# Moving query turns, last projections and cache-gather waits in a two-layer kernel

## The edit

Queries: PE turns them at the end of unit `at` 0 and not inside `at` 1; SP issues the next load directly behind that; ACT's copy waits for the scores of the pair before, since it overwrites their queries; DVE's low half goes ahead of the normalizations.

Gathers: each cache chunk has its own counting semaphore, and the new rows of a chunk wait for that chunk alone.

End: the projections of pairs 14 and 15 go behind the logits and the places of pair 15, with a second buffer for the last pair's outputs (`oT_last`). The total counts are formed with the last places. DVE rounds row numbers instead of POOL. The rows of the lists are worked out first (`rows_ready`), the experts of the tiles after them (`tiles_ready`); list loads of the first 22 tiles wait only for the entries of the first choice. Constants for this are made ahead of the loop. Buffers and semaphores are renamed accordingly.

```diff
         def gather_new(pool, q):
             for c, rows in enumerate(KCH[:NCH - 1]):
                 at = q * NCH + c
+                pool.wait_ge(cache_in[c], 16 * max(q + 1, 2))
+                pool.sem_inc(taken, 1)
                 pool.indirect_dma_start(kv_t[q % KVB][0:rows, c, :], None, kv_dram,
...
@@ SP, loop over pairs, inside "for at in (0, 2)" @@
+                        if at == 0 and p + 2 < PAIRS:
+                            sp.wait_ge(qT_ps, p + 2)
+                            load_q(p + 2)
                     if p >= 1:
                         store_y(p - 1)
-                    if p + 2 < PAIRS:
-                        sp.wait_ge(qT_ps, p + 2)
-                        load_q(p + 2)
                 store_y(PAIRS - 1)
-                sp.wait_ge(entry_stored, 32 * PAIRS)
-                sp.wait_ge(tiles_ready, 1)
+                sp.wait_ge(rows_ready, 1)
+                sp.wait_ge(entry_stored[0], 16 * PAIRS)
                 for i in range(ALL_TILES):
+                    if i == TILES:
+                        sp.wait_ge(entry_stored[1], 16 * PAIRS)
...
@@ PE, places @@
+                    if p == PAIRS - 1:
+                        for n, part in enumerate((ab, counts)):
+                            mm = pe.matmul(bk(5)[:, 4 * E:6 * E], ones_sq[:, :], part[:, :, :].rearrange("p a e -> p (a e)"),
+                                           start=(n == 0), stop=(n == 1))
...
@@ PE, loop over units @@
                     if n + 2 < UNITS:
                         score(n + 2)
-                    if at == 1 and p + 1 < PAIRS:
-                        if p >= 2:
-                            pe.wait_ge(y_ready, p - 1)
-                        turn_q(p + 1)
                     turn_p(2 * n)
...
                         values(n - 1)
+                    if at == 0 and p + 1 < PAIRS:
+                        if p >= 2:
+                            pe.wait_ge(y_ready, p - 1)
+                        turn_q(p + 1)
                     if at == 2 and p >= 1:
...
                         if p + 1 < PAIRS:
                             pe.wait_ge(qT_ready, 2 * p + 4)
-                        project_o(p - 1)
+                            project_o(p - 1)
                 values(UNITS - 1)
                 places(final - 1)
                 logits(final)
+                project_o(final - 1)
+                places(final)
+                pe.wait_ge(y_ready, final)
                 project_o(final)
-                places(final)
-                pe.wait_ge(entry_ready, PAIRS)
-                pe.matmul(bk(5)[:, 4 * E:6 * E], ones_sq[:, :], counts[:, :, :].rearrange("p a e -> p (a e)"),
-                          start=True, stop=True).then_inc(all_ps, 1)
...
@@ ACT @@
                 def qT_copy(p):
                     act.wait_ge(qT_ps, p + 1)
+                    if p >= 1:
+                        act.wait_ge(score_ps, 4 * p)
...
@@ DVE, loop over units @@
                         masked(2 * n + 5)
+                    if at == 1 and p + 1 < PAIRS:
+                        qT_copy(p + 1)
                     if n + 1 < UNITS:
                         normalize(2 * n + 2)
                         normalize(2 * n + 3)
-                    if at == 1 and p + 1 < PAIRS:
-                        qT_copy(p + 1)
...
@@ POOL, loop over sequences @@
                     gather_cache(pool, q)
                     gather_own(pool, q)
                     if p >= LISTED_BEHIND:
-                        if b == 0:
-                            round_entry(p - LISTED_BEHIND)
                         list_entry(p - LISTED_BEHIND, b)
-                    pool.wait_ge(kv_gathered[q % KVB], q // KVB * GATHERS + 16 * 3)
-                    pool.sem_inc(taken, 1)
                     gather_new(pool, q)
```

More of the change, by code:

```diff
@@ L320, in bass_adaln_ffn_kernel @@
         rinv = place("rinv", (P, 8))
+        upto_own = place("upto_own", (P, E, E))
+        step_base = place("step_base", (P, 2, E))
+        row_base = place("row_base", (P, 2, TILES))
+        octal = place("octal", (P, PACK))
         assert sbuf_map[0] <= weights_at
@@ L352, in bass_adaln_ffn_kernel @@
         passed = again("passed", "prob3", (P, 2, TILES, E))
+        oT_last = again("oT_last", "stage", (P, KT, 2, C))
         ROWS = 6
@@ L524, in bass_adaln_ffn_kernel @@
         taken = sem("taken")
+        cache_in = [sem(f"cache_in{c}") for c in range(2)]
         kv_gathered = [sem(f"kv_gathered{u}") for u in range(KVB)]
@@ L588, in bass_adaln_ffn_kernel @@
         entry_ready = sem("entry_ready")
-        entry_rounded = sem("entry_rounded")
-        entry_stored = sem("entry_stored")
+        entry_stored = [sem(f"entry_stored{a}") for a in range(2)]
         mask_ready = sem("mask_ready")
@@ L1764, in _ @@
                 make_mask(1)
+                dve.wait_ge(l1_consts, L1_CONSTS - 6)
+                dve.wait_ge(counts_zero, 1)
+                dve.tensor_copy(row_0[:, :, :], row_i[:, :, :]).then_inc(l1_consts, 1)
+                dve.tensor_copy(tile_no[:, :], tile_i[:, :]).then_inc(l1_consts, 1)
+                dve.tensor_scalar(row_base[:, 0, :], tile_i[:, :], float(P), None, ALU.mult).then_inc(l1_consts, 1)
+                dve.tensor_scalar(row_base[:, 1, :], tile_i[:, :], float(P), float(SECOND), ALU.mult, ALU.add).then_inc(l1_consts, 1)
+                dve.memset(step_base[:, :, :], float(REGION)).then_inc(l1_consts, 1)
+                dve.wait_ge(l1_consts, L1_CONSTS - 1)
+                dve.memset(step_base[:, 0, E - 1:E], 0.0).then_inc(l1_consts, 1)
+                for j in range(PACK):
+                    dve.memset(octal[:, j:j + 1], float(E ** j))
+                dve.wait_ge(l1_consts, L1_CONSTS)
                 qT_copy(0)
@@ L1836, in _ @@
                 tstep(dve.tensor_copy(filled[:, :, :], total_i[:, :, :]))
[L1837 to L1840 removed]
+                tstep(dve.tensor_tensor(upto[:, :, :, :], upto_own[:, :, :].unsqueeze(1).to_broadcast([P, 2, E, E]),
+                                        filled[:, :, :].unsqueeze(2).to_broadcast([P, 2, E, E]), ALU.mult),
+                      dve.scalar_tensor_tensor(out=row_step[:, :, :], in0=filled[:, :, :], scalar=-float(P), in1=step_base[:, :, :],
+                                               op0=ALU.mult, op1=ALU.add))
+                tstep(dve.tensor_reduce(last[:, :, :], upto[:, :, :, :], AX, ALU.add))
                 by_tile = [P, 2, TILES, E]
@@ L1853, in _ @@
-                tstep(dve.tensor_reduce(packs[:, :], packing[:, :, :], AX, ALU.add),
-                      dve.scalar_tensor_tensor(out=at_row[:, :, :], in0=tile_0[:, :, :], scalar=float(P), in1=at_row[:, :, :],
-                                               op0=ALU.mult, op1=ALU.add))
-                tstep(dve.tensor_copy(packs_i[:, :], packs[:, :]),
-                      dve.tensor_copy(at_row_i[:, :, :], at_row[:, :, :]))
-                dve.sem_inc(tiles_ready, 1)
+                tstep(dve.tensor_tensor(passed[:, :, :, :], ends[:, :, :, :], row_step[:, :, :].unsqueeze(2).to_broadcast(by_tile), ALU.mult))
@@ L1860, in low_rows @@
+                tstep(dve.tensor_reduce(packs[:, :], packing[:, :, :], AX, ALU.add))
+                dve.tensor_copy(packs_i[:, :], packs[:, :]).then_inc(tiles_ready, 1)
                 def low_rows(i):
```

94 lines of the change are left out of this document (41 added, 53 removed).

## The computation

```python
x = x + _L0_ffn_ref(_L0_cond_ref(x, subjects, weights), gate_w, up_w, down_w, ...)
# second layer: q, k, v of x; q and k normalized and rotated; 8 heads on 4 key/value groups;
# each token sees up to 256 cached keys and the 64 new ones of its sequence
o = softmax(q @ k.T * SCALE + mask) @ v;  y = o @ Wo.T
top_w, top_idx = top_k(clip(y @ gate_w.T, -50, 50), 2);  rw = softmax(top_w)
vals = einsum('tk,tks->ts', rw, (deltas * sigmoid(importance))[top_idx])
x = x + y @ W.T + segment_sum((y[:, cols] * vals).T, rows).T
```

## The kernel as it stood

| | |
|---|---|
| runs | 982.99, 985.54, 990.58 us, median 985.54 |
| profiled execution | 991.06 us, span from first to last instruction 989.5 us |
| mean granted PE clock of the span | 0.937 |
| busy: PE, DVE, ACT, POOL | 888.9 us (90%), 651.2 (66%), 382.9 (39%), 431.0 (44%) |
| chain that ended last, by engine | PE 50%, DVE 16%, DMA 14%, issue 8%, POOL 4%, ACT 4% |
| stretches | first layer to 440 us, attention loop 455 to 808, expert stage 827 to 976 |

### Its profile

How to read it: one execution, slowest core, us unless ns; L and a number is a source line. 1 busy time by engine, 2 the same in 40 slices (tenths; PEclk the granted TensorE clock), 3 DMA queues, 4 the chain that set the end, 5 groups by cost and what they waited for, 6 DMA issues and landing times.

```text
span 989.5 us, 15012 instructions
## 1 busy us (share of the span) xinstructions
PE 888.9 (90%) x4085; PEld 637.7 (64%) x4085; DVE 651.2 (66%) x1875; ACT 382.9 (39%) x869; POOL 431.0 (44%) x492
## 2 busy tenths in 40 slices
PE   5699998999899999967898999998999985999994
PEld 5688656874687478525566666665656654888773
DVE  5654589867886799495657767777766762444332
ACT  2522232224222332464545556766655530111110
POOL 3302334444344300005434665556565523666773
PEclk8599998999999999995879999999999996999998
DMA  8645454023302310544223344434333204743772
GB/s 230 239 127 197 159 198 138 1 49 81 92 1 46 120 43 1 173 147 118 77 60 93 76 115 104 113 104 128 102 97 90 61 23 130 223 148 87 126 114 31
DMA packets 66360, 105.44 MB, mean 107 GB/s; under 512 B 29811, under 2 KB 31107, under 8 KB 66158
## 3 DMA queue, kind: packets, MB, share of 16 engines
q0 software_dynamic: 30368, 50.69, 20.2%
q1 hardware_dynamic: 34974, 52.14, 17.0%
q10 hardware_dynamic: 944, 1.74, 0.6%
HBM read 91.63 MB, written 37.49 MB: 130 GB/s over the span
## 4 chain that ended last, share of the span: by engine, by line
PE 50%; DVE 16%; DMA 14%; issue 8%; POOL 4%; ACT 4%; SPq 2%; DVEq 0%; POOLq 0%; ACTq 0%
PE bank L799 14%; PE bank L810 8%; PE bank L948 6%; PE bank L933 6%; DMA mine<-list_dram 6%; PE bank L922 4%; PE bank L913 3%; PE bank L832 3%; DMA q_t<-q_dram 3%; POOL out_dram L2044 2%; DMA up_raw<-in_up_t 2%; DMA out_dram<-z_sb,mine 2%; PE bank L892 2%; PE bank L942 2%; DVE raw L1612 2%
## 5 line engine op out<-in xcount | busy, mean ns | idle before, releaser
L549 POOL DMA_INDIRECT kv_t<-kv_dram,own_new x64 | 68.9, 1076 | 179.3 <-DMA kv_dram<-kv_out 111.6
L933 PE MATMUL bank<-pT,kv_t 128*128 128x256 f32 (+1 forms) x384 | 115.6, 422 | 0.0
L832 PE MATMUL bank<-wqkv,x1T 128*128 128x512 f32 x256 | 112.1, 593 | 1.4 <-ACT x1T L1098 1.4
L1680 DVE CUSTOM_DVE_ANT_0 prob<-bank,mask 128x320 f32<-128x320 f32 x128 | 57.8, 487 | 71.8 <-PE bank L913 65.4
L1187 ACT ACTIVATE pT<-bank 128x384 f32<-128x384 f32 x128 | 55.8, 486 | 118.9 <-PE bank L922 118.3
L534 POOL DMA_INDIRECT kv_t<-in_kv_cache,own_cache x64 | 67.0, 1047 | 57.8 <-PE bank L933 39.3
L1086 ACT ACTIVATE silu<-bank,gs 128x512 f32<-128x512 f32 x44 | 30.2, 690 | 158.2 <-PE bank L799 158.2
L832 PEld LDWEIGHTS bank<-wqkv,x1T 128*128 128x128 f32 x256 | 47.7, 190 | 57.5 <-issue 57.5
L933 PEld LDWEIGHTS bank<-pT,kv_t 128*128 128x128 f32 (+1 forms) x384 | 64.1, 193 | 30.1 <-issue 22.2
L799 PE MATMUL bank<-hT_hi,gate_w 128*128 128x512 f32 x176 | 72.7, 413 | 6.9 <-DVE hdn L1523 5.3
L1256 ACT ACTIVATE zT_hi<-bank 128x512 fp32r<-128x512 f32 x44 | 26.3, 598 | 131.9 <-PE bank L1024 131.9
(11 more groups left out here) (313 smaller groups left out, 2005.2 us busy)
## 6 DMA issues: line engine op xcount, KB each, us to landing
table_dram<-wexp POOLq DMA_DIRECT2D x16, 512.0 KB, 2.9
xr<-in_x SPq DMA_DIRECT2D x4, 1024.0 KB, 6.8
yx_dram<-x SPq DMA_DIRECT2D x16, 256.0 KB, 2.3
q_dram<-q_out SPq DMA_DIRECT2D x16, 256.0 KB, 2.1
kv_dram<-kv_out SPq DMA_DIRECT2D x16, 256.0 KB, 2.3
early_stage<-table_dram SPq DMA_DIRECT2D x8, 512.0 KB, 8.1
q_t<-q_dram SPq DMA_DIRECT2D x16, 256.0 KB, 3.6
stage<-table_dram SPq DMA_DIRECT2D x16, 256.0 KB, 3.2
```

The source lines that it names most:

```text
L549: pool.indirect_dma_start(kv_t[q % KVB][0:rows, c, :], None, kv_dram, bass.IndirectOffsetOnAxis(own_new[0:rows, at:at + 1], 0), bounds_che ...
L832: mm = pe.matmul(bk(2 * (j % 2) + half), x1T[:, k, j * P:(j + 1) * P], wqkv[:, k, half * T:(half + 1) * T], start=(k == 0), stop=(k == KT ...
L933: mm = pe.matmul(bk(O_BANKS[q % 2])[:, gp * 2 * P:(gp + 1) * 2 * P], kv_t[q % KVB][0:rows, c, v:v + 2 * HD], pT[0:rows, n % 2, c, :, :].re ...
L1680: dve.tensor_tensor_reduce(prob[s % PROBS][:, :], bk(s % 2)[:, 0:KEYS], mask[:, s // 4 % 2, :], MASKED, MASKED, ALU.add, ALU.min, mx[:, s ...
```

## Expected

TensorE, busy 90% of the span, was taken as the bound, with VectorE's backlog holding each pair's first score. Queries 4.2 + gathers 10.0 + end 4.4 + setup 0.2 = 18.8 off 991.06 gave 972 us, by itself 966 to 980.

## On the chip

Run time went down by 1.0%.

The changed kernel took 974.94 us (median of 11 runs, 968.24 to 981.89), the kernel before 986.3 us in 11 runs beside it (979.19 to 996.0): ratio 0.9895, 95% interval 0.9865 to 0.9925. Timed again later it was 980.17 against 990.97, with the same ratio (0.9856 to 0.9934). The forecast was 972. The profiled execution took 974.22 us (span 972.6, mean granted clock 0.950).

A forecast was written before the change was run, and what follows sets the result against it.

The forecast's parts named there:

- Common pair worth 0: Attention loop: queries sooner gain 0 per common pair, as VectorE's backlog holds the next pair's first score near 712.7.
- rival (a): Loop: listed waits are the price, VectorE's backlog melts; 18.9 + 6 instead of 4.2, some 951 to 958 us; chance 0.10.
- the pause named: Sign in the new trace: 1.3 to 1.6 us pause at most pairs' first score, keys' low half ending just before.
- Query term 4.2: Loop, queries sooner: 1.4 us at 605, 0.85 at 776, 2 of 6 us of short half-clock spells; sum 4.2.
- Gather term 10.0: Stall at sequence 4: chunk gathers land 2.6 us sooner, 7.4 us of half clock behind it goes; together 10.0.
- the 7.4 us of clock: Cost of half clock from sequence 4's keys (490.26) to the score of 508.02: 17.76 us against 10.3 of work.
- the spread of the three runs: Whole runs of the kernel before: spread of 7.6 us, taken as the size of the 7.4 us half clock.
- End term 4.4: After the loop: 3.5 from the last projection, 1.9 from list rows, less 0.4 for placements and 0.6 for SP's queue.
- 1 us more as a bound: End: the first fetch also waits for the last store of y to land, bounding the loss at 1 us more.
- The setup's 0.2: End path: two casts leave it for constants' setup on VectorE in idle time before the loop; gain 0.2 us.
- The 18.8: Whole kernel: total gain in us, 4.2 + 10.0 + 4.4 + 0.2, taken off the profiled 991.06 us.
- Rival (c): Second unit of a pair: single pause of about 1.5 us drops TensorE to 1.2 GHz, 7.4 us per stretch; chance 0.07.

The follow-up runs named there:

- the gather part alone: Kernel before with only the gather change: a counting semaphore per cache chunk, new rows waiting for that chunk alone; 983.31 us, ratio 0.9961 (0.9917 to 1.0005).
- the end alone: Kernel before with only the end change (last projections behind the places, rounding on VectorE, list rows first); 987.95 us, ratio 0.9984 (0.9935 to 1.0033).
- a kernel of this family: Changed kernel with VectorE's deferred expert work in the third unit and the keys' low half ahead of the normalizations; 997.38 us, ratio 1.0094 to before.
- the two kernels with a pause at the list places: Changed kernel with keys' low half ahead of normalizations, 981.71 us; the same plus VectorE's expert work in the third unit, 997.38 us.

## Review

### Why the prediction was right, and where only in sum

- **Common pair worth 0: right.** It took 20.99 us in the mean before and 21.01 after. The reading of a gapless VectorE was right, rival (a) was wrong, and the pause named (1.3 to 1.6 us, the keys' low half ending just before it) stands at 1.24 to 1.32 in eleven pairs. I had missed that the turning would take 0.13 us more in its new place and the values 0.16, which use up what the waits gave.
- **Query term 4.2: the mechanism was not mine.** At equal clock the part is worth 0.9 us. Alone it made runs some 6 us faster, mostly through 12 us less half-clock time (standard error 4); I had priced the spells in the loop at 2 us, and in the profiled loop there were four short spells after against three before. Why queries turned sooner go with less half-clock time stays open: the two waits of a pair became one, but I ran nothing that splits the same idleness in one way and the other.
- **Gather term 10.0: right in the trace, too high over the runs.** The stall fell from 3.36 to 1.45 us (1.45 or less in nine executions; I had said 0.8, below 1.2, so the profiled one missed that mark), TensorE resuming 3.8 us after the issue of the last part instead of the 2.8 I took; keys to score 10.14 us where 17.76 less 7.4 gave 10.4; the stretch -9.26. But the 7.4 us of clock do not show over whole runs: alone the part is worth 4 to 5 us, and on top of the other two 0.6 by the ratios, 3 at equal clock. The failed step is taking what one execution won back at this place for the gain of all runs. Whether other runs of the kernel before lacked that half clock, or whether it turns up elsewhere once it is gone here (30.7 us in the loop of the gather part alone against 10.2), stays open. Nor is this stretch alone the source of the spread of the three runs, as I took it: with the gather part alone the runs still went from 978.74 to 989.77 us.
- **End term 4.4: 3.5, the projection alone.** The list rows end 3.34 us after the last entry row (I said 3.4), but that entry row comes 7.03 us after the last logits and not 6.12: a cast more, one step of 0.42 us that took 0.17, and two gaps of 0.21 and 0.16 cost 0.9 where I had 0.4. The 1.1 us left are lost between the list rows and the first fetch (3.50 us before, 4.63 after), where the last store now stands ahead of the list loads and lands at 803.32, 1.23 us ahead of the fetch; I had taken 0.6 for this queue and named 1 us more as a bound. Which of the two, the queue or the landing, holds the fetch the traces do not split. The setup's 0.2 can't be seen: from the first transposes of the output weights to the first score it takes 13.24 to 16.36 us in the traces (14.23 before, 14.02 with the end alone, 13.33 and 16.36 with the whole change).
- **The sum.** The 18.8 was too much: 974.22 is 16.8 below the profiled execution of before, of which 4.4 are the first layer's, and the medians differ by 11.4. That 972 still came within 3 us of 974.94 is in part luck: 7.4 us too much gain stands against a base 4.8 us too high, since I took the sum off the profiled execution and not off the median (986.3 beside the changed kernel). Within the sum, too, the query part was too low and the other two too high.
- **Rival (c)**, slower by single pauses that bring the clock down, did not come with the change, but a kernel of this family has it: with pauses of 1.20 and 0.81 us in a pair the half-clock time was 129 us against 116 and the kernel 0.9% slower than before, through longer pairs and half clock together.

### What to carry to other kernels

Before you pull an operand forward, look whether the engine that makes it has a gap at all; if it runs on without one, move other work off it, and off each engine ahead of it in the chain, to where they idle beside the longest product. A wait with a stretch at half clock behind it may give back more than its length when it goes, but how much of that shows in whole runs was uncertain here, so split measured times by granted clock before you credit a part.

### What the runs showed of the hardware

- Work added to TensorE did not slow the kernel, and in one stall made it faster: 20 transposes there, results unused, gave a ratio of 0.9951 (0.9917 to 0.9985) to the kernel without them. Six in the pause of each pair took the ratio to the kernel before from 0.9895 to 0.9855, with overlapping intervals.
- One kernel on one chip had 100 to 161 us of half-clock time in 35 runs, and 982 to 1006 us.
- In the traces of the kernel before, of the changed one (two executions) and of the end alone, 14 short half-clock spells lie between the first projection and pair 15. Nine began 0.06 to 0.23 us behind the start of a projection and one 0.07 ahead of it, right after the few-column products of places and logits; four began 13.6 to 17.3 us behind it, around the pause. The ten other traces have 32 more there, some of them longer: 16 began 0.06 to 1.2 us behind the start of a projection, ten 16.2 to 18.1 us behind it, and six of 6.8 us each, in the two kernels with a pause at the list places, 0.5 to 1.0 us behind the end of that pause.
